# More late weight preparations, plain products in two more steps, and an earlier preparation moved on VectorE

### Which function is being tuned?

```python
xn = _layernorm(x)                                   # x: (8, 2048, 1024)
# attention
q, k, v = (xn @ W.T for W in (Wq, Wk, Wv))           # 16 heads of 64
qf, kf = softplus(q) + 1e-6, softplus(k) + 1e-6
kv, z  = kv + k_t v_t^T, z + k_t                     # scanned over the 2048 rows
out_t  = (q_t kv) / (q_t z + 1e-6)
s = out @ Wo.T
# feed-forward, w = (q - 128) * scales, groups of 128 rows
h = _layernorm(xn) * gamma + beta
y = silu(h @ dequant(fc1) + fc1_bias)                # 1024 -> 4096
f = xn + 0.5 * (y @ dequant(fc2) + fc2_bias)         # 4096 -> 1024
x = x + s * silu(f)
```

### What was edited?

Five things are altered together.

1. The preparations beside the attention start two units later: `prep_of(u)` gives pair `u - 2`. 26 pairs are prepared there, and the last six in feed-forward steps 2 to 13 (twelve half pairs, where there were eight). The buffers alternate from the first pair on.
2. DVE's first dequantisation of a unit moves from ahead of `divide(u)` to between `min_k` and `max_k`.
3. ACT's parts of the eight feed-forward input tiles (`h_affine`, `h_x` at `AT_A`, `h_t` at `AT_T`) move to later output-projection tiles.
4. Steps 15 and 30 use plain products too (`PLAIN`): 16 tiles and 96 matmuls for each, 16 DVE reads, four w2 tiles loaded where there were seven, and six y operands where there were seven.
5. The folds of a half now belong to steps 14 and 29, and POOL does all twelve of them at the beginning of steps 16 and 31. The stores of the first half's result are reordered accordingly.

```diff
-GT = [1, 0, 3, 2]
-LT_ = [(1, i // 2) if i % 2 == 0 else (3, i // 2) for i in range(8)] + [
-    (0, i // 2) if i % 2 == 0 else (2, i // 2) for i in range(8)]
+YOPP = [4, 5, 3, 1, 6, 2]
+ZWP = {3: 3, 4: 0, 5: 1, 6: 2}
+ZOPS = {1: [(4, 3), (5, 5)], 3: [(3, 3), (6, 1)], 0: [(4, 4), (5, 6)], 2: [(3, 4), (6, 2)]}
+GT = [1, 3, 0, 2]
...
-NPA = 28
+NPA = 26
+def prep_of(u):
+    return u - 2 if 2 <= u < NPA + 2 else None
 def prep_at(k):
     if k >= NPA:
         return 2
-    return 0 if k % 2 == 0 or k == 1 else 1
+    return k % 2
 def po_at(k):
-    return 1 if k % 2 == 1 and 3 <= k < 26 else 0
+    return 1 if k % 2 == 1 and k < 24 else 0
...
+PLAIN = (NSUB - 1, NST - 2, NST - 1)
+def tiles_of(s):
+    if s == NST - 1:
+        return [(t, nt) for a in [(1, 3), (0, 2)] for nt in range(4) for t in a]
+    return [(t, nt) for t in (1, 3, 2, 0) for nt in range(4)]
+PLAIN_AT = [[r] for r in range(12)] + [[12, 13], [14, 15]]
+LATE = 2 * (NPAIR - NPA)
+LATE_AT = 2
+def late_step(g):
+    return g - LATE_AT if 0 <= g - LATE_AT < LATE else None
...
-AT_A = [3, 4, 9, 10, 15, 16, 21, 22]
-AT_T = [5, 7, 11, 13, 17, 19, 23, 25]
+AT_A = [3, 4, 9, 11, 17, 19, 24, 26]
+AT_T = [5, 6, 12, 14, 20, 22, 27, 28]
...
 # SP
             def load_prep(k):
                 j = same_place(prep_at, k)
-                if k == 3:
+                if k == 1:
                     sync.wait_ge(thd, 32)
...
-                if 1 <= u <= NPA:
-                    keep_prep(u - 1)
-                if u + 1 < NPA:
-                    load_prep(u + 1)
+                if prep_of(u - 1) is not None:
+                    keep_prep(prep_of(u - 1))
+                if prep_of(u + 1):
+                    load_prep(prep_of(u + 1))
...
 # POOL
-                if g == NSUB + 1:
+                if g in (NSUB, NST - 1):
                     for nt in range(4):
-                        fold(g - 2, 2, nt)
+                        fold(g - 1, 0, nt)
+                        fold(g - 1, 1, nt)
+                    for nt in range(4):
+                        fold(g - 1, 2, nt)
                 y_lo(g, 0)
...
-            for nt in range(4):
-                fold(NST - 2, 2, nt)
...
 # DVE, attention
-                if u < NPA:
-                    p_dequant(u, 0)
                 if u < 2:
-                    x_lo(u + 2, 0, 2)
-                    p_dequant(u, 1)
-                    x_lo(u + 2, 2, 4)
+                    x_lo(u + 2, 0, 4)
                 divide(u)
                 if u < 2:
                     x_lo(u + 2, 4, 8)
                 if nu < NU:
                     min_k(nu)
+                if prep_of(u) is not None:
+                    p_dequant(prep_of(u), 0)
+                if nu < NU:
                     max_k(nu)
                 o_lo(u)
-                if 2 <= u < NPA:
-                    p_dequant(u, 1)
+                if prep_of(u) is not None:
+                    p_dequant(prep_of(u), 1)
...
 # DVE, feed-forward
+            def z_whole(s, e):
+                t, nt = tiles_of(s)[e]
+                H = s // NSUB
+                z = zt(*c_tile(t, nt))
+                vector.wait_ge(zd, zb(s) + e + 1)
+                if s - 1 in PLAIN:
+                    vector.wait_ge(zev, tile_at(s - 1, t, nt))
+                elif t == 1:
+                    vector.wait_ge(gfd, 12 * H + 2 * nt + 2)
+                elif t == 3:
+                    vector.wait_ge(fdd, 8 * H + 2 * nt + 2)
+                elif t == 0:
+                    vector.wait_ge(zev, eb(s - 1) + read_at(4, nt) + 1)
+                else:
+                    vector.wait_ge(gfd, 12 * H + 8 + nt + 1)
+                vector.tensor_tensor(z, bank(zbank(s, e)), z, ALU.add).then_inc(zev, 1)
...
-                            if g == NSUB and 20 <= v < 24:
-                                folds(g - 1, v - 20)
+                    if g - 1 in PLAIN:
+                        for e in PLAIN_AT[r]:
+                            if g - 2 not in PLAIN and 4 <= e < 8:
+                                folds(g - 1, e - 4)
+                            z_whole(g - 1, e)
...
-            for nt in range(4):
-                folds(NST - 2, nt)
...
 # PE
+            def z_tile(s, e):
+                t, nt = tiles_of(s)[e]
...
+                tensor.wait_ge(zev, read_last(zb(s) + e - 5))
                 for i in range(2):
-                    w, y = ops[i]
-                    inst = mm3(b, w2_at(s, w, nt, 0), w2_at(s, w, nt, 1),
+                    w, y = ZOPS[t][i]
+                    inst = mm3(bank(zbank(s, e)), w2_at(s, w, nt, 0), w2_at(s, w, nt, 1),
                                y_at(s, y, 0), y_at(s, y, 1), start=(i == 0), stop=(i == 1))
                 inst.then_inc(zd, 1)
...
-                    if g >= 1:
+                    if g >= 1 and g - 1 not in PLAIN:
                         z_mm(g - 1, 2 * r)
                         z_mm(g - 1, 2 * r + 1)
+                    if g - 1 in PLAIN:
+                        for e in PLAIN_AT[r]:
+                            z_tile(g - 1, e)
```

More of the change, by code:

```diff
@@ L167, with before, zb, eb @@
 NST = 2 * NSUB
+PLAIN = (NSUB - 1, NST - 2, NST - 1)
+def before(s, normal, plain):
+    return sum(plain if i in PLAIN else normal for i in range(s))
+def zb(s):
+    return before(s, 28, 16)
+def eb(s):
+    return before(s, 32, 16)
+def yb(g):
+    return before(g, 7, 6)
+def pb(g):
+    return before(g, 2, 0)
+def tiles_of(s):
+    if s == NST - 1:
+        return [(t, nt) for a in [(1, 3), (0, 2)] for nt in range(4) for t in a]
+    return [(t, nt) for t in (1, 3, 2, 0) for nt in range(4)]
+def tile_at(s, t, nt):
+    return eb(s) + tiles_of(s).index((t, nt)) + 1
+def w2_items(s):
+    return [3, 4, 5, 6] if s in PLAIN else list(range(7))
+def w2_done(s):
+    return sum(16 * len(w2_items(i)) for i in range(s % 2, s + 1, 2))
+def used_up(s, j, y):
+    s, j = divmod(7 * s + j - RING, 7)
+    if s < 0:
+        return 0
+    if s not in PLAIN:
+        return zb(s) + 4 * j + 4
+    e = [i for i, (t, _) in enumerate(tiles_of(s)) if j in [o[y] for o in ZOPS[t]]]
+    return zb(s) + max(e) + 1 if e else 0
+def read_last(i):
+    s = max(s for s in range(NST) if zb(s) <= i)
+    v = i - zb(s)
+    return eb(s) + (v if s in PLAIN else read_at(v // 4, v % 4, 1)) + 1
+PLAIN_AT = [[r] for r in range(12)] + [[12, 13], [14, 15]]
+def late_stores(n):
+    return [16 * len(range(i, n, 3)) for i in range(3)]
+LATE = 2 * (NPAIR - NPA)
+LATE_AT = 2
+def late_step(g):
+    return g - LATE_AT if 0 <= g - LATE_AT < LATE else None
 def turn_bank(b, j):
@@ L369, in zbank @@
         def zbank(s, v):
-            return 3 + (28 * s + v) % 5
+            return 3 + (zb(s) + v) % 5
         def w2_slot(s, j):
@@ L546, in _ @@
             load_x_rows(2)
+            load_x_rows(3)
             load_prep(0)
-            load_x_rows(3)
             for u in range(NU):
@@ L649, in load_w2 @@
             def load_w2(s, j):
+                if used_up(s, j, 0):
+                    sync.wait_ge(zd, used_up(s, j, 0))
                 i = 2 * (s % NSUB)
-                m = 512 * ZW[j]
+                m = 512 * (ZWP if s in PLAIN else ZW)[j]
                 sync.dma_start(out=w2_slot(s, j).rearrange("r (h w) -> r h w", h=2),
@@ L688, in keep_late @@
                 k, kind = NPA + L // 2, L % 2
+                if L % 4 == 0 and L:
+                    for i in range(3):
+                        sync.wait_ge(lst_[i], late_stores(7 * L)[i])
                 for m in range(7):
@@ L724, in _ @@
             for g in range(NST):
-                if 1 <= g <= 8:
-                    load_late(g - 1)
                 if g >= 1:
                     for j in range(3, 7):
-                        if j == 5 and g <= 8:
-                            keep_late(g - 1)
+                        if j == 5 and late_step(g) is not None:
+                            keep_late(late_step(g))
                         if j == 5 and fin_step(g):
@@ L749, in _ @@
                 if 1 <= g < NST - 1:
-                    for j in range(3):
-                        sync.wait_ge(zd, 28 * (g - 1) + 4 * (j + 4) + 4)
-                        load_w2(g + 1, j)
+                    for j in w2_items(g + 1):
+                        if j < 3:
+                            load_w2(g + 1, j)
                 if fin_step(g):
@@ L756, in _ @@
                     load_fp(fin_step(g + 1)[0])
-                if g + 2 == NSUB - 2:
+                if late_step(g + 1) is not None:
+                    load_late(late_step(g + 1))
+                if g + 2 == NSUB - 1:
                     for i in range(3):
-                        sync.wait_ge(lst_[i], 16 * (18 if i == 2 else 19))
+                        sync.wait_ge(lst_[i], late_stores(7 * LATE)[i])
                 if g + 2 < NST:
@@ L826, in _ @@
             for u in range(NU):
-                if 1 <= u <= NPA:
-                    p_sums(u - 1, 1)
-                    p_lo(u - 1)
+                if prep_of(u - 1) is not None:
+                    p_sums(prep_of(u - 1), 1)
```

(98 more changed lines are left out.)

95 lines of the change are left out of this document (30 added, 65 removed).

### What did one profiled run look like?

The page is one execution under the profiler, slowest core; times in us unless marked ns, Lnnn a source line. Parts: engine busy times, 40 slices in busy tenths (PEclk is TensorE's granted clock), DMA queues, the critical chain, the costliest instruction groups (busy, mean ns, idle before and its releaser), DMA issues.

```text
span 2144.5 us, 36085 instructions; the slowest of 8 cores (2118.8 to 2144.5 us)
## 1 busy us (share of the span) xinstructions
PE 2041.5 (95%) x11117; PEld 1089.7 (51%) x11117; DVE 1402.7 (65%) x2263; ACT 636.4 (30%) x932; POOL 934.0 (44%) x762
## 2 busy tenths in 40 slices
PE   6897999999999998899999999999999999999995
PEld 4675676766666643344444444444444444444442
DVE  6745564555555456736777776767767776767778
ACT  4333334333333332422222222121231212121212
POOL 1247577667677300014454533232533534332347
PEclk9999999999999999999999999999999999999998
DMA  7259789897887669584444533233874555432425
GB/s 208 78 145 251 193 226 220 214 226 209 215 228 214 188 177 252 202 260 145 143 174 143 175 106 119 84 124 115 259 219 140 177 148 175 145 128 84 135 82 186
DMA packets 165465, 370.65 MB, mean 173 GB/s; under 512 B 13680, under 2 KB 89248, under 8 KB 163744
## 3 DMA queue, kind: packets, MB, share of 16 engines
q1 hardware_dynamic: 152032, 336.89, 54.5%
q10 hardware_dynamic: 13248, 31.46, 5.0%
HBM read 265.52 MB, written 102.79 MB: 172 GB/s over the span
## 4 chain that ended last, share of the span: by engine, by line
PE 77%; DMA 8%; DVE 4%; issue 2%; POOL 2%; DVEq 2%; ACT 2%; SPq 1%; POOLq 1%; ACTq 1%
PE PS L1685 19%; PE PS L1686 19%; PE PS L1687 19%; PE PS L1691 14%; DMA RH<-fs 2%; PE PS L1801 2%; DMA RW<-xt 1%; PE PS L1756 1%; PE PS L1797 1%; DMA r_sc<-RW 1%; DMA RW<-st_sc 1%; PE PS L1778 1%; DMA w_sc<-RH 1%; PE PS L1764 1%; PE PS L1866 1%
## 5 line engine op out<-in xcount | busy, mean ns | idle before, releaser
L1216 DVE TENSOR_TENSOR RX<-PS,RX 128x512 f32<-128x512 f32 x976 | 626.9, 684 | 205.8 <-PE PS L1687 201.6
L840 POOL TENSOR_TENSOR RW<-RW 128x512 bf16<-128x512 f32 x223 | 258.0, 1164 | 831.5 <-ACT RW L1609 827.6
L1691 PE MATMUL PS<-RX,RW 128*128 128x512 bf16 x1536 | 351.9, 382 | 16.7 <-ACT RH L1453 16.7
L1685 PE MATMUL PS<-RH,RW 128*128 128x512 bf16 x896 | 341.1, 381 | 1.0 <-ACT RH L1453 1.0
L1686 PE MATMUL PS<-RH,RW 128*128 128x512 bf16 x896 | 340.9, 380 | 0.0
L1687 PE MATMUL PS<-RH,RW 128*128 128x512 bf16 x896 | 340.9, 380 | 0.0
L1685 PE MATMUL PS<-RW,RX 128*128 128x512 bf16 x732 | 279.7, 382 | 15.7 <-DVE RX L1216 8.9
L1686 PE MATMUL PS<-RW,RX 128*128 128x512 bf16 x732 | 279.7, 382 | 0.0
L1687 PE MATMUL PS<-RW,RX 128*128 128x512 bf16 x732 | 279.5, 382 | 0.0
L1591 ACT ACTIVATE RW<-RW,b1s 128x512 f32<-128x512 f32 x128 | 92.3, 721 | 526.6 <-DVE RW L1294 524.9
L1691 PEld LDWEIGHTS PS<-RX,RW 128*128 128x128 bf16 x1536 | 152.5, 100 | 184.2 <-issue 24.4
(11 more groups left out here) (132 smaller groups left out, 2773.6 us busy)
## 6 DMA issues: line engine op xcount, KB each, us to landing
RW<-w_sc SPq DMA_DIRECT2D x32, 1792.0 KB, 8.4
RX<-w_sc SPq DMA_DIRECT2D x180, 256.0 KB, 3.9
w_sc<-RH SPq DMA_DIRECT2D x32, 896.0 KB, 6.0
w_sc<-RW SPq DMA_DIRECT2D x24, 896.0 KB, 8.5
RW<-fq SPq DMA_DIRECT2D x41, 512.0 KB, 12.5
RW<-fs SPq DMA_DIRECT2D x41, 512.0 KB, 15.0
RH<-fq SPq DMA_DIRECT2D x23, 512.0 KB, 8.3
RH<-fs SPq DMA_DIRECT2D x23, 512.0 KB, 10.2
```

The lines of the kernel that those rows point to most:

```text
L840: gpsimd.tensor_tensor(y_at(g, j, 1), yt(q[o]), y_at(g, j, 0), ALU.subtract).then_inc(yop, 1)
L1216: vector.tensor_tensor(z, src, z, ALU.add).then_inc(zev, 1)
L1685: tensor.matmul(out, lh, rh_, start=start, stop=False)
L1691: return tensor.matmul(out, ll if i == 2 else lh, rl if i == 1 else rh_, start=start and i == 0, stop=stop and i == 2)
```

### How fast was the old version?

| | us |
|---|---|
| time, median of 3 runs | 2139.69 (2138.89 to 2145.42) |
| profiled execution: its own time | 2146.16 |
| its span, slowest core (core 3) | 2144.5 |
| spans of the eight cores | 2118.8 to 2144.5 |
| PE busy | 2041.5 (95%) |
| DVE busy | 1402.7 (65%) |
| POOL busy | 934.0 (44%) |
| ACT busy | 636.4 (30%) |
| DMA queues' packets, share of 16 engines | 59.8% |
| granted PE clock, mean | 0.982 of full speed |

### Did it help?

Faster: a run takes 2.4% less time than it did.

The changed kernel takes 2089.51 us (median of 5 runs) against 2139.69 us; the ratio is 0.9764, with a 95% interval of 0.9734 to 0.9793. The profiled execution has a span of 2087.8 us, and the cores lie between 2074.8 and 2087.8 us, so that the spread among them halved, from 25.7 to 13.0 us.

What follows compares the result with a forecast made beforehand. PE was taken to bound the kernel, busy 270.00 of 270.00 us in the middle of the feed-forward. The terms 5 - 12 - 8 - 4 - 15 gave -34, taken as 31 us less: 2109 us, range 2095 to 2124 us.

Steps and rivals of the forecast that it cites:

- That PE bounds the kernel: Middle of the feed-forward: PE busy 270.00 of 270.00 us, 0.216 us a matmul; time comes only from its waits and slow clock.
- 24 matmuls cost 5 us: Steps 15 and 30: 96 matmuls for 84, so 24 x 0.216 = 5 us more, paid in full.
- Early attention: 161 to 214 us: alternating buffers and dequantisation behind divide end PE's idle time, longest wait 10.1 us; 12 us gained.
- The projection: Output projection: PE waits 15.2 us for ACT's evacuations behind unready input tiles; issuing those later gains 8 us.
- The middle: 1500 to 1550 us: DVE's folds cost 4.6 us of PE idle; half the reads in step 15 save 4.
- The end: Before the last 16 tiles: waits for DVE's adds and folds, about 13 us, and 2 of slow clock go; 15 us.
- The discount of 3 us for the slowest core: Whole kernel: of the sum of -34 us only 31 were taken, since the slowest core may keep some waits.
- The strongest way to end slower: Attention: late load before K's maximum holds next unit's scores; 10.1 us in four units more, 40 us, about 2148; slower 0.05.

### Why the prediction missed by 20 us

The kernel became 50.2 us faster (2089.51 for 2139.69 us) because PE lost 38.3 us of idle time and 13.9 us of half clock in six separate places, less 5.2 us for 24 added matmuls (means of the cores, which fell by 48.7 us; 1.7 of them are in none of these terms). The two largest are early attention, 18.7 us in units 1 to 4, and the output projection, 12.0 us. 31 us were forecast, with a range that began at 2095. Two steps failed: the sum left out waits in early attention and in step 1 of the feed-forward, and it counted waits at the end that lie elsewhere.

- **That PE bounds the kernel, and that 24 matmuls cost 5 us.** Right. PE ran without a gap at 0.216 us for a matmul in both kernels, and around steps 16 to 18 the changed kernel shows 553 matmuls in 119.00 us.

- **Early attention, 12 us forecast, 18.7 measured: the step that failed by its size.** The forecast priced one wait, 10.1 us in units 3 and 4, and that stretch gave 9.7. It left out a second wait, 6.1 us in unit 1, where DVE's row scaling released PE's transposes late; unit 1 gave 8.3 us, 6.1 of them idle and 2.1 slow clock. The reason given (a dequantisation that waits for a load that waits for a shared buffer) holds for units 3 and 4 only. There DVE stood 6.54 us for the scales of weight pair 3, issued at 144.98 us behind the load of pair 2, which had waited for pair 1's buffer until 140.7 us. A second chain, through the store of pair 1 (17.07 us) and the load of pair 4's scales (24.15 us), ends at divide in unit 4, where PE waits another 0.8 us. In the kernel before, core 3:

```profile
171.22 2.52 DVE L987 SCALAR_TENSOR_TENSOR RW<-RW 128x1024 f32<-128x1024 int32 x1 [6.54 <-DMA RW<-fs]
...
175.13 1.09 PE L1813 MATMUL PS<-ident,RW 128*128 128x128 f32 x4 [10.12 <-DVE RW L1057]
```

In unit 1 the cause is POOL: its two instructions of 1792 columns, 3.6 us each, held two DVE instructions of 8 columns for 3.4 us each, where they take 0.16. With POOL's work cut into pieces of 256 columns and the early start kept, unit 1 took 32.2 us and not 38.9. The Trainium skill, "SBUF — State Buffer", section "SBUF: two separate sides", states that VectorE and GpSimd share a pair of SBUF ports as an exclusive lock, held for the whole instruction, so that the other one blocks; of VectorE's operations it names those with two SBUF inputs and those in a two-port mode. The traces agree: the held DVE instructions end with POOL's, after 3.4 us with the long ones and 0.56 with the short ones.

- **What carried the early gain.** Both named parts did, but not side by side. Starting the preparations in unit 0 again brought back 13.9 us in units 1 to 4; moving the dequantisation back alone brought back 1.7; both together brought back the whole loss, units 3 and 4 at 45.1 us against 45.3 before. The price of the later start wasn't foreseen: with the early start units 5 to 31 took 549.4 us and not 556.1, since the preparations end two units sooner, and so the later start is worth only 4.5 us in the time (2094.03 against 2089.51). The buffers that the first pairs share came back together with the early start, so how much of it is theirs isn't shown.

- **The projection, 8 us forecast, 12.0 measured.** The mechanism was right: ACT stood up to 11.9 us at an input tile that DVE hadn't finished (core 3, below), and didn't evacuate PE's banks. With the old places alone put back the kernel took 2096.38 us, and the stretch 8.8 us more. The size was off in two ways: the slow clock behind the waits (3.1 us) wasn't in the sum, and the slowest core had lost more than the mean (17.7 us idle, and 178.8 us for the stretch, which core 3 now does in 157.0).

```profile
857.42 2.37 ACT L1467 ACTIVATE RW<-RW,bs,gs 128x1024 f32<-128x1024 f32 x2 [11.93 <-DVE RW L1104]
```

- **The middle, 4 us forecast before the cost of a plain step.** Measured 5.8 us after that cost, so about 8.4 gross: 5.7 of idle and 2.4 of slow clock. With plain products back out of steps 15 and 30, and the folds as they were, the three steps took 117.2 us again; whether the halved reads or the moved folds give the gain wasn't separated. The forecast had one wait of 4.6 us here; there was another of 2.1 us one step later, and the slow clock.

- **The end, 15 us forecast, 6.0 net or 8.6 gross measured: the step that was wrong.** The forecast counted most of two rows, 11.0 and 6.1 us, as waits before the last 16 tiles. The row of 11.0 us, a sum over 900 to 2145 us, holds three waits: 4.3 in step 1, near 970 us, and 4.6 and 2.1 in the middle. None is at the end, and the 4.6 us had been counted once already, as the gain in the middle. Only the 6.1 us for the fold lie before the last tiles, with 2.3 us of slow clock. PE's waits on the two releasers from 1500 to 1650 us and from 2060 us to the end, in the kernel before:

```profile
PE PS L1685 <- DVE RX L1216: 6.7, 2, 4.6
```

```profile
PE PS L1685 <- DVE RX L1273: 6.1, 1, 6.1
```

What follows the last matmul, 17.0 us, didn't change (16.9).

- **Not in the forecast at all: step 1, 4.4 us.** A late preparation in step 1 waited 8.0 us for its load on DVE, ahead of the reads of PSUM. The change's later late preparations removed it: with them in step 1 again steps 0 and 1 took 61.6 us instead of 55.9.

- **The discount of 3 us for the slowest core went the wrong way.** Most of what differed among the cores, 25.7 us, was this same waiting, above all in the projection (9.0 to 17.7 us idle), so removing it helped the slowest core more: the slowest span fell by 56.7 us (2144.5 to 2087.8), the mean by 48.7. What is left is of another kind. The slowest core of the changed kernel, core 5, waits 9.5 us for the weights of the feed-forward's first product (core 6 waits 5.7), whose load of 11.2 us is issued when DVE has finished the last input tile; it needs 168.5 us for the projection, where four cores need 157.0.

- **The strongest way to end slower** (a late load ahead of K's maximum holds the next scores, 40 us) came only in small. PE's waits for K's maximum grew from 3.9 us in 5 (core 3 before) to 8.8 us in 8 on every core, the longest 3.0, while those for divide fell from 18.0 to 1.0 us. With the dequantisation back at its old place units 5 to 31 took 559.4 us, 3.3 more than with it ahead of K's maximum.

From the 31 us of the forecast to what was measured: early attention 6.7 more, projection 4.0, middle 4.4, step 1 4.4, other stretches 1.8, the discount 3.0, the end 6.4 less, the added matmuls 0.2 less; that makes 48.7 us, the mean of the cores, and the time, which is the slowest core's, fell by 1.5 more.

What stays open: 3.2 of the projection's 12.0 us, which the order of the first two input tiles or the queues may have given; how much of the early gain is due to the buffers and how much to the start; why the load of an attention weight takes 18.86 us with the early start, behind which PE waits 4.6 us in unit 4; and what an earlier load of the feed-forward's first weights would give the slowest core.

### What carries over to other kernels?

Before adding up a row of waits, cut it by stages: a total over 1245 us held three waits, none in the stage for which it was counted. Count each wait of the bounding engine together with the slow clock behind it, and look at every row of waits near the change, not just the longest one. Work that is off the path should not begin where the path still has small steps of its own: two long GpSimd instructions cost 8.9 us of a critical stretch, and cutting them into pieces gave 6.7 of it back without moving any work.

### What did the runs show of the hardware?

- A DVE instruction of the forms TENSOR_TENSOR, TENSOR_SCALAR or SCALAR_TENSOR_TENSOR with its operands in SBUF was held until a POOL instruction that had begun before it ended, and the profile books the hold as the DVE instruction's own duration, not as idle time before it: 3.35 and 3.46 us for 128x8 elements, against 0.16. With the long POOL instructions it struck a two-operand form in the kernel before, and with the preparations started early it struck a one-operand one (L1005, TENSOR_SCALAR, 3.48 us). Not held were, in the same trace, the forms that read an operand from PSUM (0.69 us for 128x512 with and without POOL at work) and RECIPROCAL on 128x8 (0.20 us both ways).
- The same hold stands behind smaller waits later. In the kernel before, core 3, 18 dequantisations of 1024 columns lasted 4.1 to 4.4 us and not 1.22, and in three units, where one stood ahead of divide, PE waited 1.8 to 2.1 us:

```profile
358.67 3.59 POOL L810 TENSOR_TENSOR RW<-RW 128x1792 bf16<-128x1792 f32 x1
358.99 4.35 DVE L987 SCALAR_TENSOR_TENSOR RH<-RH 128x1024 f32<-128x1024 int32 x1
...
364.73 0.63 PE L1813 MATMUL PS<-ident,RW 128*128 128x128 f32 x4 [2.08 <-DVE RW L1057]
```

In the changed kernel, core 5, the dequantisation ahead of K's maximum lasts 3.04 us at 322.19 us, behind a POOL instruction that ends at 324.15, and PE waits 1.6 us for that maximum. No run removed these holds.
- Outside the start and the end, the kernel before lost 16.2 us to the slow clock beside 57.7 us of idle time (95.4 - 20.7 - 17.0), the changed one 2.9 beside 19.8. On core 3 of the kernel before the granted clock fell to 1.2 GHz behind waits of 2.0 us (at 534 us of the span), 2.1 (at 363 and 1588) and 2.6 (at 708) as well as behind those of 4.3 us and more, but not behind another of 2.1 us (at 860). Waits of 1.5 and 1.6 us (at 156, 324 and 492 us) on core 3 of the changed kernel, and of 2.0 and 2.3 us (at 640 and 808) on its core 5, left it at 2.4 GHz. At half clock a matmul of 512 columns starts every 0.43 us and not every 0.216. The Trainium skill, "TensorE: Matmul & The Clock Gate", Part 1, gives 426.7 and 215.7 ns for these two; the traces agree.
- Where a slow stretch lies inside a wait it costs nothing more: on core 3 of the kernel before the clock was low from 167.7 to 177.9 us, but PE was waiting until 175.1, and only 1.4 us of matmul time was lost to it.
